# Mixture-of-experts with an FP8 dense layer: the last four experts run half by half, the last third layer in two parts by features

**Profile.** The page is one execution under the profiler, slowest core; times in us unless marked ns, Lnnn a source line. Parts: engine busy times, 40 slices in busy tenths (PEclk is TensorE's granted clock), DMA queues, the critical chain, the costliest instruction groups (busy, mean ns, idle before and its releaser), DMA issues.

```text
span 114.2 us, 1429 instructions
## 1 busy us (share of the span) xinstructions
PE 100.8 (88%) x439; PEld 77.7 (68%) x439; DVE 88.0 (77%) x130; ACT 83.9 (73%) x115; POOL 64.5 (56%) x86
## 2 busy tenths in 40 slices
PE   5899999799999999999999999999999999672130
PEld 2567886588888888888888888888888888422020
DVE  1499999794444669999787999986768667699961
ACT  4369699957978888888888888888888882561630
POOL 7749349998889999830755297624070000046280
PEclk9999999999999999999999999999999999997555
DMA  3568202314980028362030394000000000000005
GB/s 115 128 195 231 99 0 64 119 18 149 334 298 3 3 95 259 108 212 69 0 92 0 129 290 178 0 0 0 0 6 0 0 0 0 0 0 0 0 0 184
DMA packets 8471, 9.64 MB, mean 84 GB/s; under 512 B 1633, under 2 KB 7049, under 8 KB 8465
## 3 DMA queue, kind: packets, MB, share of 16 engines
q1 hardware_dynamic: 8336, 9.56, 26.2%
q0 software_dynamic: 128, 0.00, 0.1%
HBM read 9.01 MB, written 0.56 MB: 84 GB/s over the span
## 4 chain that ended last, share of the span: by engine, by line
PE 67%; DVE 22%; ACT 5%; issue 4%; DVEq 0%; ACTq 0%
PE z L732 11%; PE z L731 11%; PE z L730 11%; PE z L715 5%; PE z L716 5%; PE z L719 5%; PE y L762 3%; PE y L764 3%; PE y L763 3%; PE misc L762 2%; PE misc L764 2%; PE misc L763 2%; PE z L700 2%; DVE h_lo L494 2%; DVE x_tok L693 2%
## 5 line engine op out<-in xcount | busy, mean ns | idle before, releaser
L319 POOL TENSOR_TENSOR w_lo<-w_raw,w_hi 128x256 fp32r<-128x256 f32 (+1 forms) x23 | 28.5, 1243 | 6.7 <-ACT w_hi L395 5.1
L500 DVE TENSOR_TENSOR h_lo<-h,h_hi 128x1024 fp32r<-128x1024 f32 x15 | 22.0, 1464 | 9.2 <-ACT h_hi L418 9.1
L494 DVE TENSOR_TENSOR h_lo<-h,h_hi 128x1024 fp32r<-128x1024 f32 x16 | 21.5, 1345 | 7.1 <-ACT h_hi L405 7.1
L329 POOL CAST w_hi<-w_raw 128x256 fp32r<-128x256 f32 (+1 forms) x19 | 16.8, 883 | 18.0 <-PE misc L764 7.2
L412 ACT ACTIVATE h<-z,bias_cols 128x512 f32<-128x512 f32 x30 | 20.2, 680 | 7.7 <-PE z L732 7.0
L402 ACT ACTIVATE h<-z,bias_cols 128x512 f32<-128x512 f32 x32 | 20.8, 686 | 4.5 <-PE z L719 4.5
L732 PE MATMUL z<-h_lo,w_hi 128*128 128x512 f32 x56 | 22.3, 398 | 0.0
L731 PE MATMUL z<-h_hi,w_lo 128*128 128x512 f32 x56 | 22.2, 397 | 0.0
L730 PE MATMUL z<-h_hi,w_hi 128*128 128x512 f32 x56 | 22.2, 396 | 0.0
L405 ACT ACTIVATE h_hi<-h 128x1024 fp32r<-128x1024 f32 x16 | 17.0, 1062 | 0.5
L418 ACT ACTIVATE h_hi<-h 128x1024 fp32r<-128x1024 f32 x15 | 15.9, 1061 | 0.4
(11 more groups left out here) (145 smaller groups left out, 158.4 us busy)
## 6 DMA issues: line engine op xcount, KB each, us to landing
cw_bc<-cw_rows SPq DMA_DIRECT2D x8, 512.0 KB, 5.4
w_raw<-in_L_cond_W_dram SPq DMA_DIRECT2D x16, 128.0 KB, 3.1
w_raw<-in_L_cond_W_dram SPq DMA_DIRECT2D x8, 256.0 KB, 2.9
x_tok<-in_x_dram SPq DMA_DIRECT2D x2, 256.0 KB, 3.0
out_dram<-x_tok SPq DMA_DIRECT2D x1, 256.0 KB, 2.0
out_dram<-x_tok SPq DMA_DIRECT2D x2, 128.0 KB, 2.0
bias_rows<-in_L_cond_b_dram SPq DMA_DIRECT2D x2, 8.0 KB
k_raw<-in_L_ffn_kernel_dram SPq DMA_DIRECT2D x1, 32.0 KB, 3.0
```

Of the source, the lines that this page charges most:

```text
L319: pool.tensor_tensor(w_lo[l][:, e % 2, :, :], w_raw[l][:, e % 2, :, :], w_hi[l][:, e % 2, :, :].bitcast(F32), ALU.subtract).then_inc(w_lo_ ...
L494: dve.tensor_tensor(h1_lo[:, slot, :, :], h1[:, slot, :, :], h1_hi[:, slot, :, :].bitcast(F32), ALU.subtract).then_inc(h1_lo_ready, 1)
L500: dve.tensor_tensor(h2_lo[:, slot, :, :], h2[:, slot, :, :], h2_hi[:, slot, :, :].bitcast(F32), ALU.subtract).then_inc(h2_lo_ready, 1)
```

**Old kernel.**

| what | value |
|---|---|
| time, median of 3 runs | 116.2 us (116.02 to 116.24) |
| profiled execution | 115.98 us, span 114.2 us |
| TensorE matmuls busy | 100.8 us (88%) |
| VectorE busy | 88.0 us (77%) |
| ScalarE busy | 83.9 us (73%) |
| GpSimd busy | 64.5 us (56%) |

**Computes.**

```python
h1 = relu(einsum('bsh,ehm->bsem', x, W1) + b1)        # E=8, H=128, M=256
h2 = relu(einsum('bsem,emn->bsen', h1, W2) + b2)
out_e = einsum('bsen,enh->bseh', h2, W3) + b3
cond = einsum('bseh,bse->bsh', out_e, cw).astype(bfloat16)
x_q = (cond.astype(float32) / s_in).astype(float8_e4m3fn)
k_q = (kernel.astype(float32) / s_k).astype(float8_e4m3fn)
y = dot(x_q, k_q) * (s_in * s_k)
return x + (y.astype(bfloat16) + bias)
```

**Patch.** Experts 4 to 7 run their first halves in units 8 to 11 and their second halves in units 12 to 15. The split weights have four slots in place of two, and GpSimd splits all weights before it works on the scales. The first half's sum ends in step 13 on VectorE, ahead of that step's low parts; its `q_a` stands before `relu2` of unit 13 on ScalarE, its quotient steps behind the low part of unit 13, and its `nan_marks` in step 14. The `k_q` steps move from step 8 to step 12. Layer 2 of the last unit is parted around layer 3 of unit 14, and the first half's last layer comes ahead of the last layer 3, whose features are taken as 0:128 for all 512 tokens, then 128:256 for each 256 tokens, into two banks. The helper bodies that only change `e % 2` to `e % SLOTS` are left out.

```diff
-    UNITS = [(s // 2, s % 2) for s in range(U - 4)] + [(E - 2, 0), (E - 1, 0), (E - 2, 1), (E - 1, 1)]
+    LATE = E // 2
+    UNITS = [(s // 2, s % 2) for s in range(U - 2 * LATE)] + [(E - LATE + i, h) for h in range(2) for i in range(LATE)]
+    FIRST_END = U - LATE - 1
...
+        SLOTS = LATE
...
+        last_y = {0: y[(U - 1) % RING], CUT: y[U % RING]}
+        LAST_PARTS = ((0, 0, N), (1, 0, CUT), (1, CUT, N))
...
-                if e >= 2:
-                    s = last_use(e - 2)
+                if e >= SLOTS:
+                    s = last_use(e - SLOTS)
...
-            for l, e in SPLITS[:4]:
+            for l, e in SPLITS:
                 split(l, e)
...
-            for l, e in SPLITS[4:]:
-                split(l, e)
...
+            def scaled_result(h, c0, c1, n):
+                act.wait_ge(y_ps[h], n)
+                act.activation(y_bf[:, h, c0:c1], y_bank[h, c0][:, 0:c1 - c0], ACT.Copy, scale=s_both[:, 0:1])\
+                    .then_inc(y_bf_ready[h], 1)
+
             for s in range(2, U - 1):
                 relu1(s + 1)
+                if s == FIRST_END + 2:
+                    act.wait_ge(scales_ready, 2)
+                    act.wait_ge(cond_ready, 1)
+                    act.activation(q_a[:, 0, :], cond_out[:, 0, :], ACT.Copy, scale=inv_lo[:, 0:1]).then_inc(qa_ready, 1)
+                if s == FIRST_END + 3:
+                    nan_marks(*PIECES[0])
                 relu2(s)
                 high2(s)
...
-            for m in range(MT):
+            for m, c0, c1 in LAST_PARTS:
...
             for s in range(2, U - 1):
+                if s == FIRST_END + 2:
+
+                    mix(FIRST_END)
+                    add(FIRST_END, cond_out[:, 0, :], cond_ready)
                 h1_low(s + 1)
                 units = MIXES.get(s, [s - 2])
...
-                if s == 8:
+                if s == FIRST_END + 1:
                     dve.wait_ge(k_v_ready, 1)
...
+                if s == FIRST_END + 2:
+                    dve.wait_ge(scales_ready, 1)
+                    dve.wait_ge(cond_ready, 1)
+                    dve.wait_ge(qa_ready, 1)
+                    quotient(cond_out[:, 0, :], q_a[:, 0, :], q_v[:, 0, :], 0).then_inc(qv_ready, 1)
+                    dve.wait_ge(qv_ready, 1)
+                    exponent(q_v[:, 0, :], q_m[:, 0, :]).then_inc(qm_ready, 1)
+                    dve.wait_ge(qm_ready, 1)
+                    rounder(q_m[:, 0, :], q_r[:, 0, :]).then_inc(qr_ready, 1)
...
             mix(U - 3)
-            add(U - 3, cond_out[:, 0, :], cond_ready)
...
+            add(U - 3)
             last_low(0)
-            dve.wait_ge(qm_ready, 1)
-            rounder(q_m[:, 0, :], q_r[:, 0, :]).then_inc(qr_ready, 1)
-            last_low(1)
             mix(U - 2)
             add(U - 2)
+            last_low(1)
+            last_low(2)
...
+            for n, (_, c0, c1, _) in enumerate(ends):
+                c = slice(c0, c1)
+                dve.wait_ge(l3_done, U + n)
+                dve.scalar_tensor_tensor(q_a[:, 1, c], last_y[c0][:, 0:c1 - c0], bias_col(3, last_e, 0), last_bc[:, c], ALU.add, ALU.mult)\
+                    .then_inc(piece_chain[n], 1)
+                dve.wait_ge(piece_chain[n], 1)
+                dve.tensor_tensor(cond_out[:, 1, c], q_a[:, 1, c], mixed_sum[:, 1, c], ALU.add).then_inc(piece_chain[n], 1)
...
+            s = U - 1
+            layer2(s, (0,))
+            layer3(s - 1)
+            layer2(s, (1,))
...
+            last_layer(*PIECES[0])
...
+            for i, (k, h0, h1) in enumerate(LAST_PARTS):
+                hi, lo = w_hi[2][:, e % SLOTS, k, :], w_lo[2][:, e % SLOTS, k, :]
+                pe.wait_ge(late_hi_ready, i + 1)
+                for _, c0, c1, n in PIECES[1:]:
+                    if h0 <= c0 < h1:
+                        pe.matmul(last_y[c0][:, 0:c1 - c0], hi, h2_hi[:, slot, k, c0:c1], start=k == 0, stop=False)
+                        pe.matmul(last_y[c0][:, 0:c1 - c0], lo, h2_hi[:, slot, k, c0:c1], start=False, stop=False)
+                pe.wait_ge(late_lo_ready, i + 1)
+                for _, c0, c1, n in PIECES[1:]:
+                    if h0 <= c0 < h1:
+                        last = pe.matmul(last_y[c0][:, 0:c1 - c0], hi, h2_lo[:, slot, k, c0:c1], start=False, stop=k == MT - 1)
+                if k == MT - 1:
+                    last.then_inc(l3_done, 1)
+
+            for piece in PIECES[1:]:
+                last_layer(*piece)
```

More of the change, by code:

```diff
@@ L78, in adaln_ffn @@
         ident = sb("ident", [P, P], F32)
+        SLOTS = LATE
         w_raw = [sb("w1_raw", [P, 2, 1, M], F32), sb("w2_raw", [P, 2, MT, M], F32), sb("w3_raw", [P, 2, MT, H], F32)]
-        w_hi = [sb("w1_hi", [P, 2, 1, M], F32R), sb("w2_hi", [P, 2, MT, M], F32R), sb("w3_hi", [P, 2, MT, H], F32R)]
-        w_lo = [sb("w1_lo", [P, 2, 1, M], F32R), sb("w2_lo", [P, 2, MT, M], F32R), sb("w3_lo", [P, 2, MT, H], F32R)]
+        w_hi = [sb("w1_hi", [P, SLOTS, 1, M], F32R), sb("w2_hi", [P, SLOTS, MT, M], F32R),
+                sb("w3_hi", [P, SLOTS, MT, H], F32R)]
+        w_lo = [sb("w1_lo", [P, SLOTS, 1, M], F32R), sb("w2_lo", [P, SLOTS, MT, M], F32R),
+                sb("w3_lo", [P, SLOTS, MT, H], F32R)]
         bias_rows = sb("bias_rows", [NB + E, P], F32)
@@ L318, in low_part @@
                 pool.wait_ge(w_hi_ready[l], e + 1)
-                pool.tensor_tensor(w_lo[l][:, e % 2, :, :], w_raw[l][:, e % 2, :, :],
-                                   w_hi[l][:, e % 2, :, :].bitcast(F32), ALU.subtract).then_inc(w_lo_ready[l], 1)
+                pool.tensor_tensor(w_lo[l][:, e % SLOTS, :, :], w_raw[l][:, e % 2, :, :],
+                                   w_hi[l][:, e % SLOTS, :, :].bitcast(F32), ALU.subtract).then_inc(w_lo_ready[l], 1)
             def split(l, e):
                 pool.wait_ge(w_loaded[l][e % 2], (e // 2 + 1) * 16)
-                if e >= 2:
-                    s = last_use(e - 2)
+                if e >= SLOTS:
+                    s = last_use(e - SLOTS)
                     used, count = ((z1_ready, MT * (s + 1)), (z2_ready, MT * (s + 1)), (l3_done, s + 1))[l]
                     pool.wait_ge(used, count)
-                pool.tensor_copy(w_hi[l][:, e % 2, :, :], w_raw[l][:, e % 2, :, :]).then_inc(w_hi_ready[l], 1)
+                pool.tensor_copy(w_hi[l][:, e % SLOTS, :, :], w_raw[l][:, e % 2, :, :]).then_inc(w_hi_ready[l], 1)
                 low_part(l, e)
@@ L394, in high_part @@
                 act.wait_ge(w_loaded[l][e % 2], 16)
-                act.activation(w_hi[l][:, e % 2, :, :], w_raw[l][:, e % 2, :, :], ACT.Copy).then_inc(w_hi_ready[l], 1)
+                act.activation(w_hi[l][:, e % SLOTS, :, :], w_raw[l][:, e % 2, :, :], ACT.Copy).then_inc(w_hi_ready[l], 1)
             def relu1(s):
@@ L437, in _ @@
             high2(1)
[L438 to L441, removed]
             def nan_marks(h, c0, c1, n):
@@ L446, in nan_marks @@
                 act.activation(nan_q[:, h, c0:c1], q_v[:, h, c0:c1], ACT.Copy, scale=BF16_OVERFLOW).then_inc(nan_ready[h], 1)
-            act.wait_ge(scales_ready, 2)
-            act.wait_ge(cond_ready, 1)
-            act.activation(q_a[:, 0, :], cond_out[:, 0, :], ACT.Copy, scale=inv_lo[:, 0:1]).then_inc(qa_ready, 1)
+            def scaled_result(h, c0, c1, n):
+                act.wait_ge(y_ps[h], n)
+                act.activation(y_bf[:, h, c0:c1], y_bank[h, c0][:, 0:c1 - c0], ACT.Copy, scale=s_both[:, 0:1])\
+                    .then_inc(y_bf_ready[h], 1)
+            for s in range(2, U - 1):
+                relu1(s + 1)
+                if s == FIRST_END + 2:
[4 more added lines that the diff above has]
+                    nan_marks(*PIECES[0])
+                relu2(s)
+                high2(s)
             s = U - 1
@@ L455, in _ @@
             act.wait_ge(l3_done, s - 1)
-            for m in range(MT):
+            for m, c0, c1 in LAST_PARTS:
                 act.wait_ge(z2_ready, s * MT + m + 1)
-                act.activation(h2_hi[:, slot, m, :], z2[m][:, :], ACT.Relu, bias=bias_col(2, e, m)).then_inc(late_hi_ready, 1)
-                act.activation(h2[:, slot, m, :], z2[m][:, :], ACT.Relu, bias=bias_col(2, e, m)).then_inc(h2_ready, 1)
-            nan_marks(*PIECES[0])
+                act.activation(h2_hi[:, slot, m, c0:c1], z2[m][:, c0:c1], ACT.Relu, bias=bias_col(2, e, m))\
+                    .then_inc(late_hi_ready, 1)
+                act.activation(h2[:, slot, m, c0:c1], z2[m][:, c0:c1], ACT.Relu, bias=bias_col(2, e, m))\
+                    .then_inc(h2_ready, 1)
+            scaled_result(*PIECES[0])
             for h, c0, c1, n in PIECES[1:]:
@@ L467, in _ @@
                 nan_marks(*piece)
[L468 to L471, removed]
+            for piece in PIECES[1:]:
+                scaled_result(*piece)
         @block.vector
@@ L507, in mix @@
                 dve.wait_ge(cw_bc_loaded[e], 16)
-                wait(dve, summed, s - 3)
+                if s - 2 == FIRST_END:
+                    dve.wait_ge(cond_ready, 1)
+                else:
```

(82 more changed lines are left out.)

**Estimate beforehand.** TensorE sets the steady pace, about 5.6 us a unit; the tail is one serial chain through VectorE, ScalarE and short matmuls. Starting that chain 0.4 us earlier plus 0.8 us at the end gave about 1.2 us: 115.0 us, range 113.4 to 116.4.

**Effect.** The edit hardly moved the run time (-0.43%).

The changed kernel took 115.62 us against 116.22 us for the kernel before, both medians of five runs; the ratio is 0.9957, with a 95% interval of 0.9942 to 0.9973. By the ratio it is faster by 0.43%, or 0.5 us, where 1.2 us was forecast. The trace read here is therefore one of a later batch, in which the kernel took 115.66 us and its profiled execution 115.49 us; the first trace reaches layer 1 of unit 15 2.0 us later (90.66 against 88.68).

What follows compares the result with a forecast made beforehand.

Steps and rivals of the forecast that it cites:

- the sum's treatment of GpSimd: Tail: GpSimd's final first-half add leaves the end, 0.9 us should go; no cost summed for its new place.
- Moving the first half's quotient out of the tail: Tail: about 2.5 us of VectorE work and waits leave, some 2 us lost again; last chain starts about 0.4 us earlier.
- The late sum: Unit 12: k_q chain precedes first half's sum; relu 2 to 3 us late, TensorE stalls about 1.4 us, then again.
- GpSimd's adds in their new place: Last mixing: named only in the slower case, where GpSimd's adds slow the later low parts; no separate size.
- the slower outcome: Tail: both stalls add up, GpSimd slows low parts, last chain starts 1 us late, time 116.6 us; slower 0.17.
- VectorE still adding: Before the change, last matmul starts at 102.08 but VectorE comes to it only at 103.81, still adding the unit before.
- The end: After the last chain: 0.8 us more saved; first output add took 1.33 us beside GpSimd's final add, second 0.42.

Runs made afterwards that it cites:

- the first trace: Profiled run of the changed kernel in its first five runs, no further edit; it was the slow one of five, 117.5 us.

**Why the prediction was right in its direction and wrong in its size.**

The main cause of the measured 0.5 us is that GpSimd's last two adds for the first half no longer run beside the end. Before, VectorE's first output add took 1.33 us beside GpSimd's, and in the changed kernel 0.42 us. With only ScalarE's scaled result of the first half put back to its late place, so that these two adds run late again, and everything else as changed, the kernel took 116.09 us against 116.14 us before: nothing is left of the gain. The rest of the change, moving the first half's quantizing out of the tail, brought nothing on balance.

The step that failed is the sum's treatment of GpSimd: it booked the adds as gone from the end and put their price in the new place at nothing. There the last two adds took back 0.56 us of the 0.94 us saved at the end, and the two quantizing adds held back the start of the last weighting (VectorE's first step on the result of the last layer 3) by 0.82 us.

The forecast was 115.0 us, a gain of 1.2 us; measured were 115.62 us against 116.22 us. Step by step:

- **Moving the first half's quotient out of the tail.** Forecast: some 2.5 us of VectorE work and waits leave the tail, some 2 us of that come back, and the last weighting starts 0.4 us earlier. It started no earlier at all: 15.07 us behind the first matmul of layer 1 of unit 15, the common point of both traces, against 15.05 us before. This term was mis-sized, and the next two points are what ate it.
- **The late sum.** Forecast: the `k_q` steps (VectorE's seven small steps that quantize the FP8 kernel), now just ahead of the first half's sum, make ScalarE wait and its relu 2 to 3 us late, and TensorE stalls about 1.4 us ahead of layer 2 of unit 15, and again ahead of layer 3 of unit 14. The relu was 2.7 us late (89.16 against 86.44), and the stalls 0.98 and 0.71 us. The mechanism holds: with the seven `k_q` steps moved one step earlier and nothing else, ScalarE's wait fell from 2.07 to 0.56 us and the kernel took 114.26 us, 1.4 us less. The place of 1.5 us of small VectorE work thus cost more than the whole change brought.
- **GpSimd's adds in their new place.** The sum of the prediction had no term for them; only its sentence on the slower outcome named them, and it had them slow the low parts. The low parts kept their 1.22 us; what was slowed were VectorE's sums. The two quantizing adds slowed the sum of unit 12 from 0.68 to 1.78 us: with them cut to 8 of 512 columns, the last weighting started 0.82 us earlier. Before the change too a sum met them, the one of unit 14 just ahead of the last weighting, but it took only 0.98 us against 0.69 us bare. So 0.3 us of what the prediction read there as VectorE still adding was GpSimd's already. The two last adds slowed the two sums behind the last weighting from 0.42 us each to 0.54 and 0.86 us, which is 0.56 of the 0.65 us by which that stretch grew; with the scaled result late again it was 2.77 us in place of 3.33. With all four adds cut the kernel took 114.49 us, 1.6 us under the 116.12 us of the kernel before on that chip and thus more than the 1.2 us forecast; with the quantizing adds alone cut it took 115.48 us, because then a sum behind the last weighting, started earlier, ran into the bias add and took 1.26 us.
- **The end.** Forecast: 0.8 us shorter, from the slowed output add. It was 0.94 us shorter, 0.91 us of it in that add, and the last store ended 0.15 us sooner behind the last add. This term was right.

With the measured terms the sum closes: 0.02 us longer to the last weighting, 0.65 us longer around it, 0.94 us shorter behind it, 0.15 us in the last store and 0.08 us in the opening make 0.50 us, the difference of the two spans.

What stays open is how far the two costs, of the `k_q` steps' place and of GpSimd's adds, add up: no run had the `k_q` steps earlier and the GpSimd adds short at once.

**What to carry to other kernels.**

When work leaves a tail, follow it to its new place and read which engine waits there, and whose in-order queue stands behind the wait: 1.5 us of small steps ahead of one sum delayed ScalarE, then VectorE, then TensorE, and cost 1.4 us. If a slowdown comes from two engines that work side by side, moving the one moves the slowdown too; look at what the other does in the new place before the whole of it is booked as saved. Taking away one of two such meetings may show almost nothing (0.18 us here) while both together show 1.2 us, so try them together before a cost is called small.

**What the runs showed of the hardware.**

VectorE adds that read two tensors from SBUF did not run at a lower rate beside a GpSimd add, they ran behind it. Rows of the kernel before:

```profile
101.36 1.80 POOL L380 TENSOR_TENSOR q_s<-q_v,q_r 128x512 f32<-128x512 f32 x1 [15.75 <-DVE q_r L608]
...
102.73 0.98 DVE L519 TENSOR_TENSOR mixed_sum<-mixed_sum,part 128x512 f32<-128x512 f32 x1
...
109.81 1.15 POOL L388 TENSOR_TENSOR x_tok<-x_tok,y_bf 128x512 f32<-128x512 f32 x1
109.91 1.33 DVE L693 TENSOR_TENSOR x_tok<-x_tok,y_bf 128x256 f32<-128x256 f32 x1
```

GpSimd's last add spans 109.81 to 110.96 and VectorE's, begun at 109.91, ended at 111.24, 0.28 us after it. In the run of the changed kernel with GpSimd's two quantizing adds of the first half cut to 8 of 512 columns, GpSimd's bias add ended at 104.66 and VectorE's sum at 104.94, again 0.28 us after it. The sums of 512 columns ended 0.55 us after GpSimd's add, both before (103.71 behind 103.16) and in the changed kernel (99.47 behind 98.92). The weighting, which reads one of its two tensors from PSUM, took 0.47 us beside GpSimd's last add of the changed kernel (104.73, with GpSimd at work from 104.60 to 105.81) and 0.48 us without it.

It goes in the other direction too. Rows of the same run, with the quantizing adds on 8 columns:

```profile
94.50 1.22 DVE L510 TENSOR_TENSOR h_lo<-h,h_hi 128x1024 fp32r<-128x1024 f32 x1
...
94.66 1.11 POOL L388 TENSOR_TENSOR q_s<-q_v,q_r 128x8 f32<-128x8 f32 x1 [22.01 <-DVE q_r L627]
...
95.86 0.21 POOL L390 TENSOR_TENSOR cond_q<-q_s,q_r 128x8 bf16<-128x8 f32 x1
```

The first of two adds of 8 columns, begun 0.16 us after VectorE's low part, ended 0.05 us after it (95.77 behind 95.72) and took 1.11 us; the second, beside a weighting that reads PSUM, took 0.21 us. At full width the first took 2.21 us in the changed kernel, where it came as late behind a low part. The second, begun at 96.71, came behind the low part of 96.54 in the same way, and so the sum of unit 12 waited for an add that had itself waited.

The Trainium skill, page "SBUF — State Buffer", section "SBUF: two separate sides", states this: a VectorE instruction with two SBUF inputs and a GpSimd instruction that reads SBUF take a shared pair of ports as an exclusive lock, and whichever starts first has it for its whole length. The traces agree with that rule in both directions: 0.28 us behind GpSimd's add, 0.05 us behind VectorE's low part.
